# Value products of two query tiles at a time, and the projections dealt out anew

### What is the reference?

```python
dot = jnp.einsum('bqhd,bkhd->bhqk', q * scale, k * scale)
dot = jnp.where(causal, dot, -jnp.inf)
att = jax.nn.softmax(dot, axis=-1)
out = jnp.einsum('bhqk,bkhd->bqhd', att, v).reshape(bs, n, h * hd)
return out @ w_u + b_u
```

### What does the change do?

In an odd step i the value products of the tiles i-3 and i-2 are made together: a block of keys that both tiles need is one product of 256 columns instead of two of 128. Even steps have no value products. PT holds four tiles instead of two. The eight fills, one per step before, now stand at (step, head) as in FILL_AT; a fill of head 1 lies between the scores and the transposes of head 1, and it is emptied after the exponential or maximum of head 1.

```diff
--- before.py
+++ after.py
@@ -246,7 +246,7 @@
         KL = sb("KL", [P, 2, 2, N], F32R)
         V = sb("V", [P, 2, BT, P])
         probs = sb("probs", [P, 2, 2, N])
-        PT = sb("PT", [P, 2, 2, N])
+        PT = sb("PT", [P, 2, 4, N])
         OT = sb("OT", [P, N])
         YT = sb("YT", [P, T])
         zero_tile = sb("zero_tile", [P, 2 * ZR * C // P // ZPARTS])
@@ -297,6 +297,7 @@
 
         FILLS = [("q", 0, "act"), ("q", 1, "act"), ("k", 0, "dve"), ("k", 1, "act"),
                  ("y", 0, "dve"), ("y", 1, "dve"), ("v", 0, "act"), ("v", 1, "act")]
+        FILL_AT = {(0, 0): 0, (0, 1): 1, (2, 0): 2, (3, 0): 3, (4, 0): 4, (4, 1): 5, (6, 0): 6, (6, 1): 7}
         FIRST = [f for f in FILLS if f[0] != "y"]
         A_PAIR = sum(f[2] == "act" for f in FILLS)
         D_PAIR = sum(f[2] == "dve" for f in FILLS)
@@ -333,6 +334,8 @@
 
 
         ONE = 1
+        SUM0 = 2
+        SUMS = BT // 2
         EXP0 = 2
 
         def load_all(block):
@@ -357,7 +360,7 @@
                 nc.gpsimd.memset(V[:, 1, :, :], 0.0)
                 nc.gpsimd.memset(OT[:, :], 0.0)
                 nc.gpsimd.memset(zero_tile[:, :], 0.0)
-                nc.gpsimd.memset(PT[:, :, 0, :], 0.0)
+                nc.gpsimd.memset(PT[:, :, 2, :], 0.0)
                 nc.gpsimd.memset(rowsum[:, 1, :, :], 1.0)
 
                 for tile in (picks.row_of, picks.expert_of, picks.earlier):
@@ -432,7 +435,7 @@
         @block.tensor
         def _(pe):
             pe.sem_inc(run_turned, ONE)
-            pe.sem_inc(summed, ONE)
+            pe.sem_inc(summed, SUM0)
             pe.wait_ge(pair_loaded[0], 32)
             pe.wait_ge(cst_loaded, 32)
             for n, (kind, half, _) in enumerate(FIRST):
@@ -479,16 +482,27 @@
 
             def sum_values(j, u, i):
 
-                pi, pu = (i - 2) % BT, (u if i >= 2 else 1 - u)
+                two, pu = (i - 3) % BT, (u if i >= 2 else 1 - u)
                 pe.wait_ge(pt_dve, ONE + (2 * j + u) * EV_PAIR + ev_count(i - 2))
                 pe.wait_ge(pt_act, ONE + (2 * j + u) * EV_PAIR + ev_count(i - 2))
-                if pi % GT == 0:
-                    pe.wait_ge(o_copied, 2 * (2 * j + u) + 1 + pi // GT)
-                for k in range(pi + 1):
+                if two % GT == 0:
+                    pe.wait_ge(o_copied, 2 * (2 * j + u) + 1 + two // GT)
+                at = two % GT * P
+
+                def product(h, k, a, b, start, stop):
+                    cols = slice(at + a * P, at + b * P)
+                    return nc.tensor.matmul(O[OWN[h], cols].rearrange("p (t c) -> p t c", c=P),
+                                            V[:, pu, k, h * HD:(h + 1) * HD],
+                                            PT[:, h, two % 4 + a:two % 4 + b, k * P:(k + 1) * P], start=start, stop=stop)
+
+                if two == 0:
+                    pieces = [(0, 0, 1, True, True), (0, 1, 2, True, False), (1, 1, 2, False, True)]
+                else:
+                    pieces = [(k, 0, 2, k == 0, False) for k in range(two)]
+                    pieces += [(two + 1, 1, 2, False, False), (two, 0, 2, False, True)]
+                for piece in pieces:
                     for h in range(2):
-                        last = nc.tensor.matmul(O[OWN[h], (pi % GT) * P:(pi % GT + 1) * P],
-                                                V[:, pu, k, h * HD:(h + 1) * HD], PT[:, h, pi % 2, k * P:(k + 1) * P],
-                                                start=(k == 0), stop=(k == pi))
+                        last = product(h, *piece)
                 last.then_inc(summed, 1)
 
             def turn_rinv(pair, half):
@@ -500,34 +514,40 @@
                                                rinv_wide[:, half * GT + k, :, :].rearrange("p h d -> p (h d)"), ident[:, :])
                 last.then_inc(rinv_turned, 1)
 
+            def fill(j, u, f):
+                kind, half, _ = FILLS[f]
+                if f == 0:
+                    pe.wait_ge(pair_loaded[1 - u], 32 * (j + 1) if u == 0 else 32 * (j + 2))
+                pe.wait_ge(g_act, A_FIRST + (2 * j + u) * A_PAIR + g_before(FILLS, f, "act"))
+                pe.wait_ge(g_dve, D_FIRST + (2 * j + u) * D_PAIR + g_before(FILLS, f, "dve"))
+                if kind == "y":
+                    pe.wait_ge(ot_scaled, 2 * (2 * j + u) + 1 + half)
+                    pe.wait_ge(wu_loaded[1 - u], 16 * (j + 1))
+                n = (2 * (j % 4) + 1 if u == 0 else 2 * ((j + 1) % 4)) if kind == "v" else 0
+                pair_fill(kind, half, 1 - u, n)
+
             with pe.Fori(0, NP // 2) as j:
                 for u in range(2):
                     for i in range(BT):
                         scores(j, u, i, 0)
-                        kind, half, _ = FILLS[i]
-                        if i == 0:
-                            pe.wait_ge(pair_loaded[1 - u], 32 * (j + 1) if u == 0 else 32 * (j + 2))
-                        pe.wait_ge(g_act, A_FIRST + (2 * j + u) * A_PAIR + g_before(FILLS, i, "act"))
-                        pe.wait_ge(g_dve, D_FIRST + (2 * j + u) * D_PAIR + g_before(FILLS, i, "dve"))
-                        if kind == "y":
-                            pe.wait_ge(ot_scaled, 2 * (2 * j + u) + 1 + half)
-                            pe.wait_ge(wu_loaded[1 - u], 16 * (j + 1))
-                        n = (2 * (j % 4) + 1 if u == 0 else 2 * ((j + 1) % 4)) if kind == "v" else 0
-                        pair_fill(kind, half, 1 - u, n)
+                        if (i, 0) in FILL_AT:
+                            fill(j, u, FILL_AT[i, 0])
                         if i == 2:
                             turn_rinv(2 * j + u, 0)
                         turn(j, u, i, 0)
                         scores(j, u, i, 1)
                         if i == 2:
                             turn_rinv(2 * j + u, 1)
-                        sum_values(j, u, i)
+                        if (i, 1) in FILL_AT:
+                            fill(j, u, FILL_AT[i, 1])
+                        if i % 2:
+                            sum_values(j, u, i)
                         turn(j, u, i, 1)
 
             J = NP // 2
             for h in range(2):
                 turn(J, 0, 0, h)
-            for i in (0, 1):
-                sum_values(J, 0, i)
+            sum_values(J, 0, 1)
             for half in range(2):
                 turn_rinv(NP, half)
             pe.wait_ge(wu_loaded[1], 16 * (J + 1))
@@ -585,14 +605,14 @@
                 for r, (a, b) in enumerate(blocks_of(pi)):
                     act.wait_ge(run_turned, ONE + before + m + r + 1)
                     if r == 0:
-                        act.wait_ge(summed, ONE + 2 * BT * j + BT * u + i)
-                    nc.scalar.activation(PT[:, 1, pi % 2, a * P:b * P], TP[(m + r) % 2][:, 0:(b - a) * P],
+                        act.wait_ge(summed, SUM0 + SUMS * (2 * j + u) + (i // 2 if i % 2 else i // 2 - 1))
+                    nc.scalar.activation(PT[:, 1, pi % 4, a * P:b * P], TP[(m + r) % 2][:, 0:(b - a) * P],
                                          ACT.Copy).then_inc(pt_act, 1)
 
             def copy_output(j, u, i):
 
                 pi = (i - 2) % BT
-                act.wait_ge(summed, ONE + 2 * BT * j + BT * u + i + 1)
+                act.wait_ge(summed, SUM0 + SUMS * (2 * j + u) + i // 2 + 1)
                 if i == 5:
                     act.wait_ge(proj_ready, len(FIRST) + (2 * j + u) * BT + 6)
                 nc.scalar.activation(OT[:, (pi // GT) * GC:(pi // GT + 1) * GC], O[:, :], ACT.Copy)\
@@ -602,7 +622,6 @@
                 for u in range(2):
                     for i in range(BT):
                         s = 2 * BT * j + BT * u + i
-                        kind, half, who = FILLS[i]
                         if i == 2 or i == 6:
                             copy_output(j, u, i - 1)
                         for h in range(2):
@@ -613,8 +632,9 @@
                             nc.scalar.activation(probs[:, h, i % 2, 0:w], S[h][:, 0:w], ACT.Exp,
                                                  bias=negmax[:, i % 2, h:h + 1],
                                                  accum_out=rowsum[:, u, i, h:h + 1]).then_inc(exp_ready, 1)
-                            if h == 0 and who == "act":
-                                act.wait_ge(proj_ready, len(FIRST) + (2 * j + u) * BT + i + 1)
+                            kind, half, who = FILLS[FILL_AT[i, h]] if (i, h) in FILL_AT else (None, None, None)
+                            if who == "act":
+                                act.wait_ge(proj_ready, len(FIRST) + (2 * j + u) * BT + FILL_AT[i, h] + 1)
                                 if kind == "q":
                                     act.wait_ge(q_split, (2 * j + u + 1) * 2)
                                 if kind == "k":
@@ -673,8 +693,8 @@
                 for r, (a, b) in enumerate(blocks_of(pi)):
                     dve.wait_ge(run_turned, ONE + before + r + 1)
                     if r == 0:
-                        dve.wait_ge(summed, ONE + 2 * BT * j + BT * u + i)
```

(10 more changed lines are left out.)

### Where does the old version spend its time?

How to read it: one execution, slowest core, us unless ns; L and a number is a source line. 1 busy time by engine, 2 the same in 40 slices (tenths; PEclk the granted TensorE clock), 3 DMA queues, 4 the chain that set the end, 5 groups by cost and what they waited for, 6 DMA issues and landing times. The chain is left out here.

```text
span 1758.9 us, 36739 instructions
## 1 busy us (share of the span) xinstructions
PE 1485.0 (84%) x11896; PEld 1129.9 (64%) x11896; DVE 1070.8 (61%) x2084; ACT 886.3 (50%) x1922; POOL 721.0 (41%) x432
## 2 busy tenths in 40 slices
PE   4799999999999999999999999999558702857780
PEld 2577777777777777777777777777446402645550
DVE  5466676666766656666666666676559307458613
ACT  2466666666666666666666666666313201212210
POOL 2543344433445334453334543344221753122474
PEclk8799999999999999999999999999858856976755
DMA  6110000000000000000000000000160333012136
GB/s 233 52 34 17 16 16 16 22 27 16 16 16 16 33 16 16 16 16 33 16 16 16 16 33 16 16 16 16 25 169 12 59 49 81 1 44 60 45 37 152
DMA packets 73988, 67.28 MB, mean 38 GB/s; under 512 B 13536, under 2 KB 64736, under 8 KB 73696
## 3 DMA queue, kind: packets, MB, share of 16 engines
q1 hardware_dynamic: 64736, 58.96, 11.0%
q0 software_dynamic: 9216, 7.87, 3.2%
HBM read 29.85 MB, written 20.19 MB: 28 GB/s over the span
## 5 line engine op out<-in xcount | busy, mean ns | idle before, releaser
L613 ACT ACTIVATE probs<-S,negmax 128x640 f32<-128x640 f32 (+7 forms) x512 | 379.7, 742 | 348.0 <-DVE negmax L700 332.8
L700 DVE TENSOR_REDUCE negmax<-S 128x1 f32<-128x640 f32 (+7 forms) x512 | 386.2, 754 | 261.1 <-PE S L459 256.2
L752 POOL TENSOR_TENSOR KL<-KT,KH 64x1024 fp32r<-64x1024 f32 x132 | 324.4, 2457 | 107.6 <-ACT KH L572 92.4
L476 PE MATMUL TP<-ident,probs 128*128 128x128 f32 x2320 | 355.2, 280 | 9.1 <-ACT PT L589 8.4
L476 PEld LDWEIGHTS TP<-ident,probs 128*128 128x128 f32 x2320 | 256.6, 141 | 159.0 <-issue 144.7
L489 PE MATMUL O<-PT,V 128*64 128x128 f32 x4668 | 313.1, 279 | 0.0
L456 PE MATMUL S<-KH,Q 128*128 128x512 f32 (+3 forms) x768 | 302.0, 393 | 10.6 <-POOL KL L752 10.6
L745 POOL TENSOR_TENSOR Q<-QT,Q 64x1024 fp32r<-64x1024 f32 x66 | 156.6, 2373 | 360.2 <-ACT Q L572 338.1
L677 DVE COPY PT<-TP 128x512 f32<-128x512 f32 (+3 forms) x386 | 203.3, 555 | 152.2 <-PE TP L476 148.7
L489 PEld LDWEIGHTS O<-PT,V 128*64 128x64 f32 x4668 | 250.9, 137 | 20.5 <-issue 5.6
L456 PE MATMUL S<-KL,Q 128*128 128x512 f32 (+3 forms) x768 | 255.6, 345 | 0.0
(11 more groups left out here) (178 smaller groups left out, 1734.2 us busy)
## 6 DMA issues: line engine op xcount, KB each, us to landing
xb<-XT SPq DMA_DIRECT2D x32, 512.0 KB, 3.2
zbuf<-zero_tile SPq DMA_DIRECT2D x16, 528.0 KB, 5.2
z_f<-zbuf SPq DMA_DIRECT2D x16, 512.0 KB, 7.3
wqk<-wqk_in SPq DMA_DIRECT2D x32, 128.0 KB, 2.0
table<-xn_f SPq DMA_DIRECT2D x8, 512.0 KB, 4.0
wu<-wu_in SPq DMA_DIRECT2D x33, 64.0 KB, 2.7
X<-x_in SPq DMA_DIRECT2D x4, 512.0 KB, 5.8
keyrow_f<-keyrow_in SPq DMA_DIRECT2D x4, 512.0 KB, 6.0
```

The source lines that it names most:

```text
L476: last = nc.tensor.transpose(TP[n % 2][:, (k - a) * P:(k - a + 1) * P], probs[:, h, pi % 2, k * P:(k + 1) * P], ident[:, :])
L613: nc.scalar.activation(probs[:, h, i % 2, 0:w], S[h][:, 0:w], ACT.Exp, bias=negmax[:, i % 2, h:h + 1], accum_out=rowsum[:, u, i, h:h + 1]) ...
L700: nc.vector.tensor_reduce(out=negmax[:, i % 2, h:h + 1], in_=S[h][:, 0:(i + 1) * P], op=ALU.max, axis=AX.X, negate=True).then_inc(max_read ...
L752: nc.gpsimd.tensor_tensor(KL[rows, par, h, :], KT[OWN[h], :], KH[OWN[h], par, h, :].bitcast(F32), ALU.subtract).then_inc(k_split, 1)
```

### How fast was the old version?

| what | value |
|---|---|
| time, median of 3 (lowest to highest) | 1758.48 us (1756.81 to 1760.06) |
| time of the profiled execution | 1760.68 us |
| its span | 1758.9 us |
| TensorE busy in the span (matmul) | 1485.0 us, 84% |
| VectorE, ScalarE, GpSimd busy | 1070.8, 886.3, 721.0 us |
| value products (line 489), TensorE | 4668 instructions, 313.1 us busy |
| transposes of the probs (line 476), TensorE | 2320 instructions, 355.2 us busy |
| projections of q and k (line 421), TensorE | 264 instructions, 146.1 us busy, 636 ns each |
| waits of TensorE named by the trace, 200 to 1160 us | 5.9 us, transposes for the copy to PT |

### What happened to the run time?

Run time went up by 3.8%.

The changed kernel takes 1826.13 us (median of 4, 1824.5 to 1827.42) against 1758.82 us (median of 4, 1756.81 to 1760.06): 67.3 us slower, ratio 1.0383 with a 95% interval of 1.0365 to 1.0401.

The account below looks back on a forecast made before the run. The prediction took TensorE to bound the kernel in the first attention. Per pair, 3.5 us lost against 1.4 gained made 2.1 net, times 32 pairs 67 us, of which 60 were taken: 1818 us, range 1778 to 1845.

Parts of the forecast that it names:

- TensorE bounds the first attention, so every wait added there is added to the end: First attention: TensorE is busy 198.81 of 200 us, so time there is its work plus whatever it waits for.
- Making two tiles' value products together saves little, since the number of columns stays: Value products: instructions per pair of heads fall from 144 to 84, columns stay; 0.8 us per pair saved in all.
- Even steps lose what covered the second head's chain of maximum, exponential and copy: Even steps: value products kept TensorE occupied during that chain; without them, new waits lose 3.5 us per pair.
- the products themselves: Value products: only instruction overhead is saved by having fewer instructions, some 0.2 us per pair.
- each of the four groups that are gone: Value products: about 0.15 us saved for each of four groups per pair that no longer stand alone.
- The wait at step 1's transposes: TensorE, ready near 838.4, waits for ScalarE to empty the second projection and copy until near 839.4: 1.0 to 1.1 us.
- Step 4, for G: The second projection waits until VectorE empties the first at 816.64; value products could start at 815.55: 1.1 us.
- Step 6 with step 7: Step 6 has the same pattern as step 4, but on ScalarE: by estimate 1.2 us of waiting.
- What step 2 leaves at step 3's transposes: A small loss per pair of heads put down to step 2: some 0.1 us.
- Of the waits before, 0.6 us were to come back: TensorE's existing waits at the transposes of odd and even steps may give back 0.6 us per pair.
- The last step of the sum: Net loss of 2.1 us per pair times 32 pairs gives 67 us, of which 60 were taken.
- Strongest way to the other side: VectorE and ScalarE catch up in long odd steps; only the 0.8 us saving remains, about 1735 us; chance of faster 0.12.

### Why was the prediction right, and where it was not exact?

The prediction was 1818 us with a range of 1778 to 1845; measured were 1826.1 us, 67.3 us slower than before. The main cause of the slowdown is that TensorE, which was hardly ever short of work in the first attention, now waits in and right after the even steps for VectorE and ScalarE: by start times 3.8 us per pair of heads against 0.7 before, 32 times. Its busy time in 200 us fell from 198.8 to 185.4 us at a full granted clock both times. The waits cost 3.1 us more and the value products saved 1.0, which leaves 2.1 us per pair, and 2.1 were measured (67.3 / 32).

**TensorE bounds the first attention, so every wait added there is added to the end.** Right. With all the work of TensorE unchanged and only ScalarE's order in two steps turned round (copy the transposes first, empty the projection second), the changed kernel gained 24.4 us, 1801.7 us.

**Making two tiles' value products together saves little, since the number of columns stays.** Right: the prediction had 0.8 us per pair, of instruction overhead and of four groups fewer; measured is 1.0 (32.3 us of busy time less over 32 pairs). Before, 28 instructions of 128 columns took 1.75 us; after, 32 instructions, most of 256 columns, took 3.46. The pace per column is nearly the same. The split was the other way round, so that the sum came near by luck: by start times the products themselves give 0.7 us (0.2 predicted), and each of the four groups that are gone 0.09 us (0.15 predicted), since what now follows the scores still starts 0.07 us behind them, where value products started 0.16 us behind.

**Even steps lose what covered the second head's chain of maximum, exponential and copy.** Right, and shown with one half of the change alone: value products by twos, each projection in its old step, no wait for the projection buffer G left, took 1788.1 us, 28.7 us slower than before in spite of the saving.

**The sizes step by step.** The wait at step 1's transposes, behind ScalarE's emptied projection and copy: 1.0 to 1.1 us predicted, 1.09 measured. Step 4, for G: 1.1 and 1.14. Step 6 with step 7: 1.2, and 0.56 + 0.59. What step 2 leaves at step 3's transposes: 0.1, and 0.27. The sum of these is 3.7 us where 3.5 were predicted; the 3.8 above have 0.17 more, which step 5 keeps of a wait that it had before. Of the waits before, 0.6 us were to come back; 0.5 did (0.7 less that 0.17).

**The last step of the sum was the one that failed.** Its terms gave 67 us, and the prediction took only 60 of them, without a row for the discount. The undiscounted 67 is what was measured. That it fits to the microsecond is luck in part: the new waits were taken 0.2 us per pair too small and the waits that come back 0.1 too large, the saving was taken 0.2 too small, and this nearly cancels.

**The wait in step 4 was rightly sized and wrongly read.** The prediction called it the cost of the second y projection waiting for G. With that projection moved to step 5 the wait for G was gone, and the kernel took 1823.7 us, no difference that the runs can measure: TensorE then waited 0.74 us at the transposes of step 5, and 0.5 us at its scores. VectorE empties the first y projection before it takes the second head's maximum (820.13 and 820.74 in the timeline of the changed kernel), so the chain behind is as long either way, and the wait for G only hid it. Another order on VectorE there was not tried.

**Strongest way to the other side: the even steps' chain shortens, since the others catch up in long odd steps, 1735 us.** It did not happen for the even steps: in step 0 the second head's exponential still starts 0.23 us after VectorE's copies end, which follow the transposes of the same step. Nor did long odd steps come free of waits. Dealing out the projections alone, with value products of one tile in each step, took 1850.9 us, 91.6 us slower than before and 24.8 us slower than both parts together; I had expected 1805 for it. There the odd step 7, without projection and with only 1.53 us of value products, left a wait of 0.55 us at the next step's transposes, which the changed kernel with 2.60 us of them in step 7 does not have. With one v projection put back from step 6 to step 7 this kernel took 1815.9 us, 35 us less; 0.41 us per pair of it came back at those transposes and 0.57 us at the wait for G in step 6.

**Why the parts do not add.** Value products by twos alone cost 28.7 us, projections dealt out alone 91.6, both together 67.3. The waits per pair by start times say the same: 0.7 us before, 2.7 and 3.4 with one part, 3.8 with both; the two increases of 2.0 and 2.7 would add to 4.7, and together they are 3.1. Each part covers some of what the other uncovers. The long value products of step 7 take away the 0.55 us at step 0's transposes. The projections that came into the even steps stand where value products are missing: the waits of about 0.5 us at the second head's transposes of step 0 and at the scores of step 5 are gone, and the one at step 5's transposes falls from 0.74 to 0.17 us.

Two passages of the Trainium skill bear on this. "Perfetto Trace Analysis", section Optimizing Tensor Performance, has independent groups of matrix products rotate through different PSUM banks, so that one is emptied while the next is computed, and calls larger products the more efficient ones. The trace agrees with both: two projections of a step through the one bank G wait 1.14 and 0.56 us for its emptying (no run here gives them a second bank), and the larger value products saved 10% of their busy time. "TensorEngine Tiling (Array Packing)", section Key Properties, says that separate tiles of the array can work in parallel. The trace agrees: the value products are half the array wide, and in the kernel before the products of 128 columns of the two heads start within 0.01 us of one another, with the next two 0.10 us later, which is 0.05 us apiece. The v projections, instructions of the same 128 columns at full width, start 0.11 us apart, one at a time.

### What carries over to other kernels?

On an engine that is hardly ever idle, a group of work can be doing two things: its own result, and covering a chain on other engines that the same step's buffers need. Before you gather such groups into every second step, work out for the emptied step how long the chain from its last block of scores to the copy that frees the buffer takes, and what is left to cover it; a saving of 1 us per pair was outweighed by 3.1 us of added waits here. Work of equal length is not an equal substitute if another engine must first empty its buffer or must empty it in the chain's way, and a wait that you remove may only uncover the one behind it.

### What was not expected?

Two parts of a change that were both meant as a rearrangement did not add: 28.7 and 91.6 us alone, 67.3 together. And the busy share hides short waits of TensorE: by start times the kernel before waits 0.7 us per pair, while the waits view has 5.9 us in 26 pairs, 0.23 each, since a product's modelled end reaches over the start of the wait.
